# The down projection's output in three half-width PSUM buffers instead of one of full width

## What was changed

The one buffer of 1024 columns becomes three of 512 columns that rotate: tile t takes numbers 2t mod 3 and 2t + 1 mod 3. For every buffer the program keeps the value of "acc" at which it was last free, and a tile waits for the values of its two buffers. The addition to acc is made in two halves with a drain between them, and "acc" rises once, after both. In the last expert each half leaves its own sum of a row, and the two sums are added before the mean is formed. The lines between these are as before.

```diff
-            st2 = sbD("st2", [128, 2], F32)
+            st2 = sbD("st2", [128, 4], F32)
...
-            pD0 = psD("pD0", [128, 1024], F32)
+            pD0 = psD("pD0", [128, 512], F32)
+            pD1 = psD("pD1", [128, 512], F32)
+            pD2 = psD("pD2", [128, 512], F32)
             
             pT3 = psD("pT3", [128, 8, 128], BF16)
             P = Prog(cnt2)
             pG, pU = [pG0, pG1], [pU0, pU1]
-            pD = pD0
+            pD = [pD0, pD1, pD2]
+            pd_free = [None, None, None]
             sG = [sG0, sG1]
             outst = [outst0, outst1]
 
                         P.emit("vector", lambda v: v.drain(), inc="hm")
                 HM_E = P.val("hm")
                 for t in range(NSLOT):
-                    def dmm(te, t=t):
+                    ba, bb_ = (2 * t) % 3, (2 * t + 1) % 3
+                    def dmm(te, t=t, ba=ba, bb_=bb_):
                         ins = None
                         for hc in range(NHC):
-                            for nb in range(2):
-                                ins = te.matmul(pD[:, nb * 512:(nb + 1) * 512],
-                                                ht_sb[:, hc, t * 128:(t + 1) * 128],
-                                                wd_sb[:, hc, nb * 512:(nb + 1) * 512],
-                                                start=(hc == 0), stop=(hc == NHC - 1))
+                            te.matmul(pD[ba][:], ht_sb[:, hc, t * 128:(t + 1) * 128],
+                                      wd_sb[:, hc, 0:512],
+                                      start=(hc == 0), stop=(hc == NHC - 1))
+                            ins = te.matmul(pD[bb_][:], ht_sb[:, hc, t * 128:(t + 1) * 128],
+                                            wd_sb[:, hc, 512:1024],
+                                            start=(hc == 0), stop=(hc == NHC - 1))
                         return ins
-                    P.emit("tensor", dmm,
-                           waits=[("wd", 16 * (e + 1)), ("hm", HM_E), ("acc", P.val("acc"))],
-                           inc="dmm")
+                    dw = [("wd", 16 * (e + 1)), ("hm", HM_E)]
+                    for bk in (ba, bb_):
+                        if pd_free[bk]:
+                            dw.append(pd_free[bk])
+                    P.emit("tensor", dmm, waits=dw, inc="dmm")
                     if e == NE - 1:
-                        P.emit("vector", lambda v, e=e, t=t: v.scalar_tensor_tensor(
-                            acc_t[:, t, :], pD[:], comb_t[:, t, e:e + 1], acc_t[:, t, :],
+                        P.emit("vector", lambda v, t=t, ba=ba: v.scalar_tensor_tensor(
+                            acc_t[:, t, 0:512], pD[ba][:], comb_t[:, t, e:e + 1], acc_t[:, t, 0:512],
                             ALU.mult, ALU.add, accum_out=st2[:, 0:1]),
                             waits=[("dmm", P.val("dmm"))])
+                        P.emit("vector", lambda v: v.drain())
+                        P.emit("vector", lambda v, t=t, bb_=bb_: v.scalar_tensor_tensor(
+                            acc_t[:, t, 512:1024], pD[bb_][:], comb_t[:, t, e:e + 1], acc_t[:, t, 512:1024],
+                            ALU.mult, ALU.add, accum_out=st2[:, 2:3]),
+                            waits=[("dmm", P.val("dmm"))])
                     else:
-                        P.emit("vector", lambda v, e=e, t=t: v.scalar_tensor_tensor(
-                            acc_t[:, t, :], pD[:], comb_t[:, t, e:e + 1], acc_t[:, t, :],
+                        P.emit("vector", lambda v, e=e, t=t, ba=ba: v.scalar_tensor_tensor(
+                            acc_t[:, t, 0:512], pD[ba][:], comb_t[:, t, e:e + 1], acc_t[:, t, 0:512],
+                            ALU.mult, ALU.add),
+                            waits=[("dmm", P.val("dmm"))])
+                        P.emit("vector", lambda v: v.drain())
+                        P.emit("vector", lambda v, e=e, t=t, bb_=bb_: v.scalar_tensor_tensor(
+                            acc_t[:, t, 512:1024], pD[bb_][:], comb_t[:, t, e:e + 1], acc_t[:, t, 512:1024],
                             ALU.mult, ALU.add),
                             waits=[("dmm", P.val("dmm"))])
                     P.emit("vector", lambda v: v.drain(), inc="acc")
+                    pd_free[ba] = ("acc", P.val("acc"))
+                    pd_free[bb_] = ("acc", P.val("acc"))
                     if e == NE - 1:
                         ob = t % 2
-                        P.emit("vector", lambda v: v.tensor_scalar(st2[:, 0:1], st2[:, 0:1], 1.0 / D, None, ALU.mult),
+                        P.emit("vector", lambda v: v.tensor_add(st2[:, 0:1], st2[:, 0:1], st2[:, 2:3]),
                                waits=[("acc", P.val("acc"))])
+                        P.emit("vector", lambda v: v.drain())
+                        P.emit("vector", lambda v: v.tensor_scalar(st2[:, 0:1], st2[:, 0:1], 1.0 / D, None, ALU.mult))
```

## The program it belongs to

```python
g = jnp.einsum('td,edh->eth', xf, w_gate)
u = jnp.einsum('td,edh->eth', xf, w_up)
h = jax.nn.silu(g) * u
out_e = jnp.einsum('eth,ehd->etd', h, w_down)
y = jnp.einsum('etd,te->td', out_e, comb)
...
x = _layernorm(x + _L0_attn_ref(...), axis=-1)
x = _layernorm(x + _L0_ffn_ref(...), axis=-1)
```

## Where the time went without the edit

| | us |
|---|---|
| time, median of 3 runs | 4496.68 (4493.07 to 4661.57) |
| profiled execution: its time | 4372.61 |
| its span on the slowest core | 4371.0 |
| TensorE matmuls busy (PE) | 3229.7, 74% |
| VectorE busy (DVE) | 1193.9, 27% |
| ScalarE busy (ACT) | 950.0, 22% |
| L804, matmuls of the down projection, busy | 624.6 |
| L804, idle time of PE before them | 200.6 |

### Profiler output for the unedited kernel

How to read it: one execution, slowest core, us unless ns; L and a number is a source line. 1 busy time by engine, 2 the same in 40 slices (tenths; PEclk the granted TensorE clock), 3 DMA queues, 4 the chain that set the end, 5 groups by cost and what they waited for, 6 DMA issues and landing times. The chain is left out here.

```text
span 4371.0 us, 49142 instructions; the slowest of 8 cores (4359.2 to 4371.0 us)
## 1 busy us (share of the span) xinstructions
PE 3229.7 (74%) x14195; PEld 1295.8 (30%) x14408; DVE 1193.9 (27%) x3454; ACT 950.0 (22%) x1948; POOL 95.1 (2%) x42
## 2 busy tenths in 40 slices
PE   3444432456867984999747989798998979899896
PEld 1222222112212121111123434343443434344342
DVE  3444455233232114111141211221222122121216
ACT  0000000333634661666501101010110101011010
POOL 0000000000000000000000000000000000000000
PEclk8777755555555555555558999999999999999999
DMA  4111021100000000000034330615133061513301
GB/s 71 34 34 33 26 87 58 32 8 15 1 13 10 1 1 22 1 1 1 5 37 53 35 46 1 62 19 53 27 36 44 1 61 19 53 27 36 45 1 78
DMA packets 215020, 129.85 MB, mean 30 GB/s; under 512 B 188640, under 2 KB 188640, under 8 KB 214768
## 3 DMA queue, kind: packets, MB, share of 16 engines
q0 software_dynamic: 200944, 76.35, 15.4%
q1 hardware_dynamic: 13824, 50.34, 3.6%
HBM read 192.51 MB, written 8.39 MB: 46 GB/s over the span
## 5 line engine op out<-in xcount | busy, mean ns | idle before, releaser
L804 PE MATMUL pD<-wd_sb,ht 128*128 128x512 bf16 x2760 | 624.6, 379 | 200.6 <-DVEq L822 189.4
L488 PE MATMUL pAV<-PT,Vs 128*65 128x512 bf16 (+3 forms) x1280 | 624.3, 563 | 105.3 <-DVEq L539 55.0
L467 ACT ACTIVATE PT<-pS 128x512 bf16<-128x512 f32 (+3 forms) x1280 | 612.8, 530 | 384.9 <-PE pS L457 372.7
L785 PE MATMUL pU<-xfT,wu_sb 128*128 128x512 bf16 x2760 | 661.7, 380 | 29.9 <-DMA wu_sb<-w_up 26.9
L775 PE MATMUL pG<-xfT,wg_sb 128*128 128x512 bf16 x2759 | 661.4, 380 | 4.3 <-DVEq L754 1.4
L791 ACT ACTIVATE sG<-pG 128x512 bf16<-128x512 f32 x352 | 210.2, 597 | 1751.9 <-PE pG L775 1751.9
L794 DVE TENSOR_TENSOR ht<-sG,pU 128x512 bf16<-128x512 bf16 x352 | 242.2, 688 | 1000.9 <-PE pU L785 1000.9
L804 PEld LDWEIGHTS pD<-wd_sb,ht 128*128 128x128 bf16 x2816 | 266.2, 97 | 559.1 <-issue 256.5
L785 PEld LDWEIGHTS pU<-xfT,wu_sb 128*128 128x128 bf16 x2816 | 275.8, 98 | 360.8 <-issue 29.4
L775 PEld LDWEIGHTS pG<-xfT,wg_sb 128*128 128x128 bf16 x2816 | 275.9, 98 | 334.6 <-issue 3.7
L457 PE MATMUL pS<-LQT,JLKT 6*128 6x512 bf16 (+3 forms) x1280 | 358.1, 537 | 4.5 <-ACT PT L467 2.2
(11 more groups left out here) (113 smaller groups left out, 1327.6 us busy)
## 6 DMA issues: line engine op xcount, KB each, us to landing
wg_sb<-w_gate POOLq DMA_DIRECT2D x8, 2816.0 KB, 26.8
wu_sb<-w_up POOLq DMA_DIRECT2D x8, 2816.0 KB, 25.8
wd_sb<-w_down POOLq DMA_DIRECT2D x8, 2816.0 KB, 20.3
xa<-x_kv SPq DMA_DIRECT2D x32, 512.0 KB, 3.5
xa<-xq SPq DMA_DIRECT2D x16, 512.0 KB, 3.7
xa<-xq_prev SPq DMA_DIRECT2D x16, 512.0 KB, 3.6
xqr<-xq SPq DMA_DIRECT2D x16, 512.0 KB, 3.6
out_q<-outst SPq DMA_DIRECT2D x16, 512.0 KB, 2.6
```

Of the source, the lines that this page charges most:

```text
L467: P.emit("scalar", lambda s, sb=sb, off=off, pslot=pslot, ncols=ncols: s.activation(PT[pslot][:, 0:ncols], pS[sb][:, off:512], AF.Exp, bia ...
L488: return te.matmul(pAV[hb][:, off:512], Vs[:, kc, h, :], PT[pslot][:, 0:ncols], start=(kc == 0), stop=(kc == K - 1))
L785: ins = te.matmul(pU[gi][:], wu_sb[:, hc * 8 + dc, :], xfT[:, dc, tc * 512:(tc + 1) * 512], start=(dc == 0), stop=(dc == 7))
L804: ins = te.matmul(pD[:, nb * 512:(nb + 1) * 512], ht_sb[:, hc, t * 128:(t + 1) * 128], wd_sb[:, hc, nb * 512:(nb + 1) * 512], start=(hc == ...
```

## Timing with the edit

The edit cost 1.2% of the run time.

The changed kernel took 4425.57 us (median; 4424.1 to 4428.8). The ratio to the kernel before is 1.0121, with a 95% interval from 1.0107 to 1.0135: slower by about 53 us. In some executions, whatever the kernel, one die or both show a lower granted clock and take longer: the 4496.68 us from which the forecast's sum started are as long as one of these (4503.3 us), and the times given here are of executions without it (the kernel before: 4369.8 to 4374.3 us, counted as 4373), or, for the pad of 176 columns, which had none clearly without it, of cores 0 to 3.

A forecast was written before the change was run, and what follows sets the result against it. It took TensorE's wait for the previous tile's whole addition, 1.57 us about 120 times, to stay in the down projection. Adding 0.18 us per wait (22 us) and 1 to 2 us gave 4497 + 24 = 4521 us, range 4490 to 4550.

The forecast's parts named there:

- the price of the split addition: Down projection, wait between tiles: second instruction 92 ns plus 0.09 us gap, together 0.18 us, times 120, is 22 us more.
- starting time: Whole kernel before the change, from which the forecast's sum started: 4497 us.
- The wait stays: Down projection: TensorE still waits for the whole addition of the tile before; nothing of the 1.57 us, about 120 times, is removed.
- The direction: Whole kernel: 0.5% slower; chances 0.02 faster by over 2%, 0.94 within 2%, 0.04 slower by over 2%.
- a wait longer by 0.8 us: Down projection: each half with its drain costs about 1.05 us; 120 waits add 96 us, giving 4593 us; chance 0.04.
- 2 x 688 - 1284 = 92 ns: VectorE's addition in the down projection: extra cost of two 512-column instructions over one of 1024 columns, about 92 ns.
- 0.09 us between two instructions with a drain between: VectorE, between the two half additions: gap with a drain, 0.09 us, added to each of 120 waits.
- the longer last tile: Last expert's normalization: the extra sum adds perhaps 1 to 2 us.
- the same sum: Whole kernel: start plus 22 us for the waits and 1 to 2 us for the last expert, 4497 + 24 = 4521 us.

The follow-up runs named there:

- the pad of 176 columns: Kernel before, whole addition and one buffer, with a drain and a memset of 176 scratch columns before the buffer's release; 4405.4 to 4414.7 us on cores 0 to 3.

## Looking back

### Why the prediction was right and where it was wrong

The change put three half-width buffers in place of one and split the addition that empties them. The main cause of its loss: all of the wait between two tiles stayed, and its length grew from 1.57 to 1.96 us, 120 times, which is 45.3 of the about 53 us; most of the rest are short falls of TensorE's granted clock that come with the longer wait. The step of the forecast that failed is the price of the split addition: it put 0.18 us on each wait, and 0.38 us were measured. Its starting time was too high besides. With the kernel before left as it was, except for a memset of scratch columns that makes its wait 1.96 us long, the time was 4421.6 us, against 4425.6 for the change and 4373 before.

- **The wait stays: right.** The forecast said that a tile always needs a buffer of the tile before, released only after both halves, and that no matmul starts before all of its waits are over. The trace after shows 120 waits as before. Three buffers of which neighbouring tiles share one, with the whole addition, took 4373.2 us. When each half waited for its own buffer and was released by itself, the waits went, except in the last expert, and the kernel took 4191.2 us: the three buffers suffice for the overlap; the semaphores and the order of the matmuls in the change did not allow it.
- **The direction: right.** Slower, by less than 2%. The forecast said 0.5%; measured were 1.2%. What it named as a way to more than 2%, a wait longer by 0.8 us, did not come.
- **The term that was mis-sized: 0.18 us per wait.** It measured 0.38 us ((234.7 - 189.4) / 120), so 45 us instead of 22. Both parts of it were read from rows of other instructions. For the second instruction the forecast took 2 x 688 - 1284 = 92 ns, from a tensor_tensor of 512 columns; the half addition is a scalar_tensor_tensor and takes 751 ns, so it is 2 x 751 - 1284 = 218 ns. The 1284 and the 751 ns give (1284 - 751) / 512 = 1.04 ns a column, and 751 - 533 = 218 ns in any one instruction: this part is paid twice. The Trainium skill, page "Advanced Engine Details and Errata", section "The Read-Write Bubble", says that the memory latency of VectorE is exposed between instructions, and advises tiles of 512 or 1024 elements. The trace agrees that two instructions cost more than one, with 2 x 751 against 1284 ns; that the 218 ns are this latency no run shows.
- **The drain was priced by the wrong pair.** The forecast took 0.09 us between two instructions with a drain between; between the two halves it is 0.15 us. And the true price of the drain is what happens without it: with it taken out, the second half starts 0.67 us after the first instead of 0.90 us, the mean wait is 1.70 us and the kernel takes 4390.3 us. So 0.26 of the 0.38 us go with the drain, since without it the two halves overlap.
- **Left out: the clock.** No step of the forecast looked at the granted clock. The down projections before ran at 2.4 GHz throughout, with pauses of 1.57 us between 4.91 us of matmuls, and a single one of 1.9 us in the last expert. After, the pauses are 1.96 us in the mean, and the clock fell to 1.2 GHz 1 to 5 times on a core, at 1.69 us or a little less each: about 8 us on the slowest core. Of these 22 falls on the eight cores 18 stand behind one of 46 pauses of over 2.1 us, and 4 behind one of the 914 others. Of the 54.5 us between the two profiled spans (4425.5 and 4371.0) 45.3 are waits, about 8 are these falls, and 0.6 us are the longer last tile (9.1 us from its first addition to the end, 8.5 before), for which the forecast had 1 to 2 us.
- **The time in microseconds missed its range** although the ratio was near: the sum started from 4497 us, and the kernel before compares with the change at 4373 us. The page of the profiled execution, with its 4372.6 us, had shown it. From there the same sum gives 4397 us, against 4425.6 measured. The two errors went opposite ways: 124 us too high a start and 29 us too little added make the 95 us by which 4521 missed.

### What to carry to other kernels

More buffers give overlap only if no buffer that the next step needs is released by the last instruction of the step before: list the buffers of neighbouring steps, and for each the semaphore value that frees it and the instruction in front of which it is awaited. When an addition on the critical wait is split, price it by the same instruction at the new size, (whole - half) for the columns and the rest paid once more, and price a drain by the start-to-start distance with and without it. And where TensorE pauses at regular times, a longer pause can cost more than its length: read the granted clock of the stretch too, and the single pauses, not only their mean.

### What the runs showed of the hardware that was not expected

The falls of TensorE's clock depend on small differences in the pause between groups of matmuls, with 4.91 us of matmuls at 2.4 GHz in each group. Regular pauses of 1.57, 1.70 and 1.92 us had none behind them. Pauses of 1.9 to 2.0 us had one in 4 of 914 cases in the change and in 5 of 472 in the kernel before with a memset of 208 columns put into the pause (cores 0 to 3); regular pauses of 2.05 us, with 300 columns, had one in 107 of 946, which makes 13 or 14 on a core with those behind longer ones, each at 1.69 us. Single longer pauses weigh more: with regular pauses of 1.70 us, all 6 falls on the eight cores stand behind the one pause of 2.3 us that each core has, and with 1.92 us 3 of 4 such pauses had one. With the 208 columns none of 8 pauses of over 2.1 us did, so one pause's length doesn't settle it, and since the time from tile to tile grows with the pause in all these kernels, no run tells the two apart. So 0.09 us more of pause (1.96 to 2.05, 208 to 300 columns) cost 4454 - 4422 = 32 us, of which the pauses themselves are 11. A memset in the pause brings them as a split addition does. The Trainium skill, page "TensorE: Matmul & The Clock Gate", section "A second HAM failure mode: psum-queue depth-cycling", tells of a kernel whose clock swings between its two levels because TensorE idles briefly between groups of matmuls; the trace agrees in kind, with 5 such falls on the slowest core after and none before.

A second VectorE instruction behind an independent one, without a drain, started 0.08 us before the first had ended (0.67 us from start to start, 0.75 us long). A wait instruction on a semaphore value that has already been reached cost 0.1 us where it stood behind the wait that blocked (2.05 against 1.96 us).

The waits of over 2.1 us in the change have at least two origins. In the last expert the third tile waits for 2.9 us, since the addition of the second tile begins only 0.19 us after VectorE has ended the normalization of the first. In the third and the sixth expert, and once more in the last, a second half addition starts 0.35 us late on all eight cores, though the profile shows nothing that it waits for; the split addition with a single buffer of 1024 columns shows the same, the whole addition and the split without the drain do not, and the cause stays open. These few waits add little by their own length, but most of the falls of the clock stand behind them.
